# Deeper weight buffers, six weight tiles ternarised on ScalarE and GpSimd, and the transposes ahead of the closing matmuls

## The chip, the cores and the metric

One Trainium2 chip, 8 cores, one program on all of them. Each core takes one of the eight batch elements: 4096 tokens of 2048 features. The metric is the device time in microseconds of the slowest core.

## What is computed

The reference, cut to what matters (x is 8 x 4096 x 2048, the feed-forward weight 2048 x 2048, Wa and Wb 64 x 2048):

```python
xn = _layernorm(x)
a = tanh(einsum('btd,sd->bts', xn, Wa) + ba);  b = tanh(... Wb ... + bb)
h_t = a_t * h_{t-1} + b_t                     # scan over the 4096 tokens
attn = xn + einsum('bts,ds->btd', hs, Wout) + bout
scale = mean(abs(weight))
w_t = clip(round(weight / (scale + 1e-10)), -1, 1)
ffn = einsum('bsi,oi->bso', xn, w_t * scale) + bias
return x + attn + ffn
```

## The kernel before

There are two stages and a loop, and each engine has one instruction stream, written out by hand. Semaphores alone set the order between the engines.

**First stage, the mean of |weight|.** SyncE loads the weight in 16 tiles of 128 rows (1 MiB each, L177) into the two halves of `wtile`. VectorE reduces each to `wpart` (L294) and adds it to `acc`. The load of tile j waits until the reduction of tile j-2 is done (`s_wabs`). When all 16 are summed, a few small instructions on VectorE and TensorE make the threshold `thr128` and its negative `nthr128`.

**Second stage, the ternary weight.** The scale is not known before, so the same 16 tiles are loaded again, from GpSimd's queue (L547) into the two halves of `outb`; the first two loads are issued at the very start, and the load of tile j waits for `s_tern` of tile j-2. For each tile VectorE makes `g_sb` = (w >= thr) (L330) and `wbn` = (w <= -thr) - g (L335), which is minus the ternary weight, in bf16, and counts `s_tern`. TensorE transposes it in 16 blocks into `ptr` (L449, two groups of 8), and ScalarE copies each group into `w_rhs` (L224). After its last load GpSimd issues 16 small DMAs (`wocv` row 64, L552), and then computes the layernorm's inverse standard deviation for x tiles 0 and 1 in `chain(0)` and `chain(1)` (L563 to L597, 21 operations on 128 x 1 tiles). VectorE makes the sums for these chains in `sums_sqs` (L347, L349).

**The loop** runs over 32 tiles of 128 tokens. In tile k TensorE does: the a/b projection `pab` (L474, L479), 64 feed-forward matmuls into `pffn` (L491, L494, then L502, L506), 4 matmuls that add the scanned state and the biases (L516 to L522, here called the closing matmuls), and the 16 transposes of the next tile's `xnb` into `ptr` (L529, L534). ScalarE copies `ptr` to `xnT` in two halves (L274, L278), applies tanh, makes `xnb` (L256) and `hsbe` (L265). VectorE scans (L369), evicts `pffn` in two halves (L380, L386) into `outb`, and makes `vv` (L396). The first feed-forward matmul of tile k+1 waits for the first eviction of tile k (`s_ev`). GpSimd runs chain(k+2) and stores the result.

The buffers that the change uses twice are `vv`, `outb`, `sqscr` and `xnT`: in the stages ahead of the loop, `vv`, `xnT` and `sqscr` stand empty.

Of the kernel before, what the change touches and what calls it, by code (L numbers as in the profile page):

```python
# [25 lines left out]
def build():  # L26
# [14 lines left out]
    with ExitStack() as est:  # L41
# [240 lines left out]
        def _(vector):  # L282
# [5 lines left out]
            vector.scalar_tensor_tensor(cneg[:, :], bo16[:, :], -1.0, bi16[:, :],  # L288
                                        OP.mult, OP.subtract).then_inc(s_cvecv, 1)
            for j in range(NW):  # L290
                sl = j % 2
                vector.wait_ge(s_wl[sl], 16 * (j // 2 + 1))
                vector.drain()
                vector.reduce_sum(wpart[:, j:j + 1],  # L294
                                  wtile[:, sl * D:(sl + 1) * D],
                                  axis=AX.X, apply_absolute_value=True
                                  ).then_inc(s_wabs, 1)
                vector.drain()
                if j == 0:
                    vector.tensor_copy(acc[:, 0:1], wpart[:, 0:1])  # L300
                else:
                    vector.tensor_tensor(acc[:, sl:sl + 1],
                                         acc[:, 1 - sl:2 - sl],
                                         wpart[:, j:j + 1], OP.add)
            vector.drain().then_inc(s_acc, 16)  # L305
            vector.wait_ge(s_psum1, 1)
# [16 lines left out]
            vector.tensor_copy(negs128[:, :], spare[:, 3:4])  # L323
            vector.tensor_copy(invs64[:, :], spare[0:64, 4:5])
            vector.drain().then_inc(s_thr, 1)
            for j in range(NW):
                sl = j % 2
                vector.wait_ge(s_wlb[sl], 16 * (j // 2 + 1))
                vector.drain()
                vector.tensor_scalar(g_sb[:, :], outb[:, sl * D:(sl + 1) * D],  # L330
                                     thr128[:, :], None, OP.is_ge)
                if j >= 2:
                    vector.wait_ge(s_wtr, 2 * j - 2)
                vector.drain()  # L334
                vector.scalar_tensor_tensor(wbn[:, sl * D:(sl + 1) * D],  # L335
                                            outb[:, sl * D:(sl + 1) * D],
                                            nthr128[:, :], g_sb[:, :],
                                            OP.is_le, OP.subtract
                                            ).then_inc(s_tern, 1)
# [23 lines left out]
            for k in range(NT):  # L363
# [39 lines left out]
        def _(tensor):  # L403
# [60 lines left out]
            for k in range(NT):  # L464
# [59 lines left out]
                if k < NT - 1:
                    j = k + 1
                    jo = (j % 2) * D
# [10 lines left out]
                    ins.then_inc(s_tr, 1)  # L537

        @block.gpsimd
        def _(g):  # L540
            g.memset(magic[:, :], MAGIC)
            g.memset(two_i[:, :], 2)
            for j in range(NW):
                if j >= 2:
                    g.wait_ge(s_tern, j - 1)
                sl = j % 2
                g.dma_start(out=outb[:, sl * D:(sl + 1) * D],  # L547
                            in_=wf_d[128 * j:128 * (j + 1), :]
                            ).then_inc(s_wlb[sl], 16)
# [92 lines left out]
```

## Time and profile before

| | us |
|---|---|
| median of 2 runs | 795.6 (795.29 to 795.9) |
| the profiled execution | 793.31 |
| its span on the slowest core (core 5) | 791.8 |
| spans of the 8 cores | 786.2 to 791.8 |

The span runs from the first to the last instruction of a core. Of core 5, the last reduction of the first stage starts at 93.4 us, the second stage's first VectorE pass at 100.5 us, its last transposes at 181.7 us, the first `xnb` of the loop at 197.7 us, and the loop's matmuls run from 202.2 us to the end, 18.17 us for each tile. The profiled execution took 1.5 us more than its span and 2.3 us less than the median of the runs.

### The profile page before, as it was taken

What the parts mean: (1) busy time and instruction counts of PE and PEld (TensorE: products, weight loads), DVE (VectorE), ACT (ScalarE), POOL (GpSimd) and SP (SyncE); (2) the same over time, 40 slices, a digit from 0 to 9 for tenths busy, and PEclk for the clock granted to TensorE, in tenths of its full rate; (3) what the DMA queues carried; (4) which work ended last, traced back from release to release, by engine and by line L of the source; (5) the groups of instructions that cost most, each with busy time, mean ns of one, the idle gap of its engine ahead of it and who ended that gap; (6) DMA issues with size and microseconds to landing.
All of it is one profiled execution on the core that took longest, in us unless ns stands there. A gap on an engine that the chain in (4) does not pass through costs nothing.

```text
span 791.8 us, 10797 instructions; the slowest of 8 cores (786.2 to 791.8 us)
## 1 busy us (share of the span) xinstructions
PE 581.3 (73%) x3548; PEld 306.4 (39%) x3548; DVE 387.8 (49%) x333; ACT 205.0 (26%) x234; POOL 209.2 (26%) x742
## 2 busy tenths in 40 slices
PE   0100033331899899999999998999999999998996
PEld 0100023221444444444444444444444444444442
DVE  0256577676345554444555445554445464455521
ACT  1300033342322323223222223323232222223220
POOL 0000011144404233332223333323332323333310
PEclk9999999999999999999999999999999999999998
DMA  8876535550122333333332333233333332332321
GB/s 188 279 249 227 199 136 187 209 212 1 54 107 107 108 108 112 127 134 129 139 107 107 107 107 108 107 110 129 134 129 139 107 107 107 107 107 107 108 87 73
DMA packets 17069, 102.99 MB, mean 130 GB/s; under 512 B 4566, under 2 KB 4598, under 8 KB 4598
## 3 DMA queue, kind: packets, MB, share of 16 engines
q1 hardware_dynamic: 9590, 51.96, 21.3%
q0 software_dynamic: 7424, 50.34, 16.4%
q8 instruction: 29, 0.48, 0.2%
q14 instruction: 26, 0.21, 0.1%
HBM read 68.73 MB, written 33.55 MB: 129 GB/s over the span
## 4 chain that ended last, share of the span: by engine, by line
PE 64%; DMA 13%; ACT 6%; DVE 6%; ACTq 3%; issue 3%; DVEq 2%; POOLq 1%; SPq 0%; POOL 0%
PE pffn L491 14%; PE pffn L494 14%; PE pffn L506 14%; PE pffn L502 14%; DMA wtile<-wf 7%; DMA outb<-wf 5%; ACT xnT L278 4%; ACTq L277 3%; DVE wpart L294 3%; PE pab L479 3%; DVE wbn L335 2%; PE ptr L529 2%; DMA bi<-bias 1%; DVEq L334 1%; ACT xnT L274 1%
## 5 line engine op out<-in xcount | busy, mean ns | idle before, releaser
L491 PE MATMUL pffn<-w_rhs,xnT 128*128 128x512 bf16 x512 | 194.8, 380 | 0.0
L494 PE MATMUL pffn<-w_rhs,xnT 128*128 128x512 bf16 x512 | 194.8, 380 | 0.0
L502 PE MATMUL pffn<-w_rhs,xnT 128*128 128x512 bf16 x512 | 194.0, 379 | 0.0
L506 PE MATMUL pffn<-w_rhs,xnT 128*128 128x512 bf16 x512 | 194.0, 379 | 0.0
L347 DVE TENSOR_REDUCE sums<-sx 128x1 f32<-128x2048 f32 x32 | 73.2, 2286 | 152.8 <-DMA sx<-x 152.6
L274 ACT COPY xnT<-ptr 128x1024 bf16<-128x1024 bf16 x31 | 31.4, 1012 | 331.3 <-PE ptr L529 321.1
L380 DVE SCALAR_TENSOR_TENSOR outb<-pffn,negs,vv 128x1024 f32<-128x1024 f32 x32 | 41.1, 1284 | 122.1 <-PE pffn L518 122.1
L563 POOL TENSOR_SCALAR mm_<-sums 128x1 f32<-128x1 f32 x32 | 9.8, 307 | 270.3 <-DVE sqscr L349 263.0
L256 ACT ACTIVATE xnb<-sx,nmr,yr 128x2048 bf16<-128x2048 f32 x31 | 64.9, 2094 | 41.6 <-POOLq L597 41.1
L502 PEld LDWEIGHTS pffn<-w_rhs,xnT 128*128 128x128 bf16 x512 | 50.1, 98 | 60.5
L506 PEld LDWEIGHTS pffn<-w_rhs,xnT 128*128 128x128 bf16 x512 | 50.1, 98 | 60.4
L349 DVE SCALAR_TENSOR_TENSOR sqscr<-sx 128x2048 f32<-128x2048 f32 x32 | 73.0, 2282 | 0.0
L491 PEld LDWEIGHTS pffn<-w_rhs,xnT 128*128 128x128 bf16 x512 | 50.3, 98 | 57.1 <-issue 0.8
L494 PEld LDWEIGHTS pffn<-w_rhs,xnT 128*128 128x128 bf16 x512 | 50.3, 98 | 57.1 <-issue 0.8
L449 PE MATMUL ptr<-sidn,wbn 128*128 128x128 bf16 x256 | 29.8, 309 | 54.0 <-DVE wbn L335 54.0
L294 DVE TENSOR_REDUCE wpart<-wtile 128x1 f32<-128x2048 f32 x16 | 36.6, 2286 | 39.9 <-DMA wtile<-wf 39.6
L547 POOL DMA_DIRECT2D outb<-wf x16 | 11.6, 726 | 159.7 <-DVE wbn L335 159.2
L449 PEld LDWEIGHTS ptr<-sidn,wbn 128*128 128x128 bf16 x256 | 26.0, 143 | 58.0 <-issue 58.0
L479 PE MATMUL pab<-xnT,wab 128*128 128x128 bf16 x512 | 39.9, 222 | 10.3 <-ACT xnT L278 10.3
L224 ACT COPY w_rhs<-ptr 128x1024 bf16<-128x1024 bf16 x32 | 32.4, 1012 | 51.9 <-PE ptr L449 50.5
L426 PE MATMUL spare<-onescol,acc 128*1 128x1 f32 x2 | 0.2, 163 | 59.6 <-DVEq L305 59.6
L396 DVE TENSOR_SCALAR vv<-sx,p1r,nmr 128x2048 f32<-128x2048 f32 x31 | 41.8, 1347 | 3.4 <-issue 0.4
(95 smaller groups left out, 579.0 us busy)
## 6 DMA issues: line engine op xcount, KB each, us to landing
sx<-x SPq DMA_DIRECT2D x32, 1024.0 KB, 6.5
y<-outb POOLq DMA_DIRECT2D x32, 1024.0 KB, 6.6
outb<-wf POOLq DMA_DIRECT2D x16, 1024.0 KB, 5.7
wtile<-wf SPq DMA_DIRECT2D x16, 1024.0 KB, 5.7
wasb<-wa SPq DMA_DIRECT2D x1, 512.0 KB
wosb<-wout SPq DMA_DIRECT2D x16, 32.0 KB, 7.4
wasb<-wb SPq DMA_DIRECT2D x1, 512.0 KB, 10.3
wocv<-cneg POOLq DMA_DIRECT2D x16, 0.2 KB, 1.9
```

The lines of the kernel that those rows point to most:

```text
L256: scalar.activation(xnb[:, jsl * D:(jsl + 1) * D], sx[:, jsl * D:(jsl + 1) * D], AF.Identity, bias=nmr[:, jsl:jsl + 1], scale=yr[:, jsl:js ...
L294: vector.reduce_sum(wpart[:, j:j + 1], wtile[:, sl * D:(sl + 1) * D], axis=AX.X, apply_absolute_value=True).then_inc(s_wabs, 1)
L347: vector.reduce_sum(sums[:, jsl:jsl + 1], sx[:, jsl * D:(jsl + 1) * D], axis=AX.X)
L349: vector.scalar_tensor_tensor(sqscr[:, :], sx[:, jsl * D:(jsl + 1) * D], 1.0, sx[:, jsl * D:(jsl + 1) * D], OP.mult, OP.mult, accum_out=sq ...
L380: vector.scalar_tensor_tensor(outb[:, ksl * D:ksl * D + 1024], pffn[:, 0:1024], negs128[:, :], vv[:, ksl * D:ksl * D + 1024], OP.mult, OP. ...
L396: vector.tensor_scalar(vv[:, jsl * D:(jsl + 1) * D], sx[:, jsl * D:(jsl + 1) * D], p1r[:, jsl:jsl + 1], nmr[:, jsl:jsl + 1], OP.mult, OP.a ...
L449: ins = tensor.transpose(ptr[:, 128 * c:128 * (c + 1)], wbn[:, sl * D + 128 * c:sl * D + 128 * (c + 1)], sidn[:, :])
L479: ins = tensor.matmul(pab[:, :], wab[:, 128 * c:128 * (c + 1)], xnT[:, xo + 128 * c:xo + 128 * (c + 1)], start=False, stop=(c == NCH - 1))
L491: tensor.matmul(pffn[:, 0:512], lhs, w_rhs[:, 2048 * c:2048 * c + 512], start=st_, stop=False)
L494: tensor.matmul(pffn[:, 512:1024], lhs, w_rhs[:, 2048 * c + 512:2048 * c + 1024], start=st_, stop=False)
L502: tensor.matmul(pffn[:, 1024:1536], lhs, w_rhs[:, 2048 * c + 1024:2048 * c + 1536], start=st_, stop=False)
L506: ins = tensor.matmul(pffn[:, 1536:2048], lhs, w_rhs[:, 2048 * c + 1536:2048 * c + 2048], start=st_, stop=False)
```

## The change

It has four parts.

1. **First stage**: four buffers in place of two (`wtile` and `vv`), so the load of tile j waits for the reduction of tile j-4.
2. **Second stage, tiles 0 to 9**: three buffers in place of two (`outb` and `sqscr`), still on VectorE.
3. **Second stage, tiles 10 to 15**: VectorE's two passes are replaced by two passes of `sign` on ScalarE, sign(w - thr) and sign(w + thr), into the two halves of `xnT`, and two on GpSimd, the sum of the halves into `g_sb` and that times -0.5 into `wbn`. TensorE waits for GpSimd (`s_acp`) in place of `s_tern`. VectorE's sums of x tile 0 wait until the signs of tile 14 are done (`s_sgn2` 5), since they write `sqscr`.
4. **Loop**: TensorE's transposes of the next tile stand ahead of the four closing matmuls.

The core of the diff (GpSimd's stream is written out tile by tile; one of its six pieces stands for all):

```diff
             for j in range(NW):
-                if j >= 2:
-                    sync.wait_ge(s_wabs, j - 1)
-                sl = j % 2
-                sync.dma_start(out=wtile[:, sl * D:(sl + 1) * D],
+                if j >= 4:
+                    sync.wait_ge(s_wabs, j - 3)
+                sl = j % 4
+                buf = wtile if sl < 2 else vv
+                so = (sl % 2) * D
+                sync.dma_start(out=buf[:, so:so + D],
...
             for j in range(NW):
+                if j >= 10:
+                    sl = j % 3
+                    buf = outb if sl < 2 else sqscr
+                    so = (sl % 2) * D if sl < 2 else 0
+                    scalar.wait_ge(s_wlb[sl], 16 * (j // 3 + 1))
+                    scalar.wait_ge(s_thr, 1)
+                    if j - 10 >= 1:
+                        scalar.wait_ge(s_acp, j - 10)
+                    scalar.drain()
+                    scalar.sign(xnT[:, 0:D], buf[:, so:so + D],
+                                bias=nthr128[:, :])
+                    scalar.drain()
+                    scalar.sign(xnT[:, D:2 * D], buf[:, so:so + D],
+                                bias=thr128[:, :]).then_inc(s_sgn2, 1)
                 for grp in range(2):
                     scalar.wait_ge(s_wtr, 2 * j + grp + 1)
...
-            for j in range(NW):
-                sl = j % 2
-                vector.wait_ge(s_wlb[sl], 16 * (j // 2 + 1))
+            for j in range(10):
+                sl = j % 3
+                buf = outb if sl < 2 else sqscr
+                so = (sl % 2) * D if sl < 2 else 0
+                vector.wait_ge(s_wlb[sl], 16 * (j // 3 + 1))
...
                 vector.wait_ge(s_x[jsl], 16 * (j // 2 + 1))
+                if j == 0:
+                    vector.wait_ge(s_sgn2, 5)
...
-                    tensor.wait_ge(s_tern, j + 1)
+                    if j < 10:
+                        tensor.wait_ge(s_tern, j + 1)
+                    else:
+                        tensor.wait_ge(s_acp, j - 10 + 1)
...
+            g.wait_ge(s_sgn2, 12 - 9)
...
+            g.drain()
+            g.tensor_tensor(g_sb[:, :], xnT[:, 0:D], xnT[:, D:2 * D], OP.add)
+            g.wait_ge(s_wtr, 2 * 12 - 2)
+            g.drain()
+            g.tensor_scalar(wbn[:, (12 % 2) * D:(12 % 2 + 1) * D],
+                            g_sb[:, :], -0.5, None, OP.mult).then_inc(s_acp, 1)
```

In the loop, the block of four closing matmuls with its waits moves from ahead of the transposes to behind them, word for word. TensorE's stream at the end of x tile 0 before:

```order
L506 MATMUL pffn<-w_rhs,xnT 128x512
L516 MATMUL pffn<-wocv,hsbe 128x512
L518 MATMUL pffn<-wocv,hsbe 128x512
L520 MATMUL pffn<-wocv,hsbe 128x512
L522 MATMUL pffn<-wocv,hsbe 128x512
L529 MATMUL ptr<-sidn,xnb 128x128 x8
L534 MATMUL ptr<-sidn,xnb 128x128 x8
L474 MATMUL pab<-sonr,babr 128x128
L479 MATMUL pab<-xnT,wab 128x128 x16
```

and the same place of the changed kernel:

```order
L537 MATMUL pffn<-w_rhs,xnT 128x512
L547 MATMUL ptr<-sidn,xnb 128x128 x8
L552 MATMUL ptr<-sidn,xnb 128x128 x8
L561 MATMUL pffn<-wocv,hsbe 128x512
L563 MATMUL pffn<-wocv,hsbe 128x512
L565 MATMUL pffn<-wocv,hsbe 128x512
L567 MATMUL pffn<-wocv,hsbe 128x512
L505 MATMUL pab<-sonr,babr 128x128
L510 MATMUL pab<-xnT,wab 128x128 x16
```

The four closing matmuls now stand between the transposes and the projection that reads what ScalarE copies from them.

GpSimd's stream in the second stage of the changed kernel, from the load of tile 12 on, with its waits (before, 16 loads were followed by the 16 small DMAs and nothing else):

```order
L701 DMA outb<-wf 128x2048 [waits s_tern]
L708 TENSOR_TENSOR g_sb<-xnT 128x2048 [waits s_sgn2,s_tern]
L711 TENSOR_SCALAR wbn<-g_sb 128x2048 [waits s_wtr]
L720 DMA outb<-wf 128x2048 [waits s_sgn2]
L727 TENSOR_TENSOR g_sb<-xnT 128x2048 [waits s_sgn2]
L730 TENSOR_SCALAR wbn<-g_sb 128x2048 [waits s_wtr]
```

Two passes over 128 x 2048 stand in GpSimd's stream for each of six tiles, ahead of the small DMAs and the chains.

ScalarE's stream from `hsbe` on, of the changed kernel (before, it was 32 copies in a row):

```order
L225 CAST hsbe<-spare 1x128 [waits s_bc,s_thr]
L244 COPY w_rhs<-ptr 128x8x128 [waits s_wtr] x20
L236 ACTIVATE xnT<-outb,nthr 128x2048 [waits s_wlb1,s_thr]
L239 ACTIVATE xnT<-outb,thr 128x2048
L244 COPY w_rhs<-ptr 128x8x128 [waits s_wtr] x2
L236 ACTIVATE xnT<-sqscr,nthr 128x2048 [waits s_wlb2,s_thr,s_acp]
L239 ACTIVATE xnT<-sqscr,thr 128x2048
```

The signs of a tile stand behind the copies of the tile before it.

## Rows read from the trace of the kernel before

**Rows 1.** The page's chain that ended last: share of the span by engine

```profile
PE 64%; DMA 13%; ACT 6%; DVE 6%; ACTq 3%; issue 3%; DVEq 2%; POOLq 1%; SPq 0%; POOL 0%
```

**Rows 2.** Windows, core 5: busy us by engine, TensorE clock, DMA share, GB/s

```profile
19.00:31.00 12.00, 0.53 (x12) 0.40 (x10) 0.00 (x0) 2.91 (x2) 0.00 (x0) 1.00 0.99 306
30.00:96.00 66.00, 2.89 (x32) 2.55 (x32) 39.12 (x32) 4.86 (x6) 0.00 (x0) 1.00 0.69 238
```

**Rows 3.** Timeline of the first stage: start, duration, engine, line, [idle before, releaser]

```profile
31.27 2.29 DVE L294 TENSOR_REDUCE wpart<-wtile 128x1 f32<-128x2048 f32 x1 [15.82 <-DMA wtile<-wf]
33.88 2.29 DVE L294 TENSOR_REDUCE wpart<-wtile 128x1 f32<-128x2048 f32 x1
...
93.40 2.29 DVE L294 TENSOR_REDUCE wpart<-wtile 128x1 f32<-128x2048 f32 x1 [0.79 <-DMA wtile<-wf]
```

**Rows 4.** Timeline of the second stage, tiles 0 and 1, and VectorE's next start

```profile
100.47 1.29 DVE L330 TENSOR_SCALAR g_sb<-outb,thr 128x2048 f32<-128x2048 f32 x1 [0.24 <-issue]
101.84 2.35 DVE L335 SCALAR_TENSOR_TENSOR wbn<-outb,nthr,g_sb 128x2048 bf16<-128x2048 f32 x1
104.29 1.29 DVE L330 TENSOR_SCALAR g_sb<-outb,thr 128x2048 f32<-128x2048 f32 x1
...
104.45 1.86 PE L449 MATMUL ptr<-sidn,wbn 128*128 128x128 bf16 x16 [4.73 <-DVE wbn L335]
104.75 0.94 POOL L547 DMA_DIRECT2D outb<-wf  x1 [101.86 <-DVE wbn L335]
105.59 2.10 ACT L224 COPY w_rhs<-ptr 128x1024 bf16<-128x1024 bf16 x2 [4.96 <-PE ptr L449]
...
110.81 1.29 DVE L330 TENSOR_SCALAR g_sb<-outb,thr 128x2048 f32<-128x2048 f32 x1 [2.81 <-DMA outb<-wf]
```

**Rows 5.** Timeline: a small TENSOR_SCALAR on VectorE and one on GpSimd

```profile
96.68 0.14 DVE L311 TENSOR_SCALAR thr<-scale_s 1x1 f32<-1x1 f32 x1
...
191.17 0.21 POOL L568 TENSOR_SCALAR msq<-msq 128x1 f32<-128x1 f32 x1 [0.16 <-issue]
```

**Rows 6.** L552 by itself (min/median/max ns); timeline from the small DMAs to the first xnb; and mm_ of a loop tile

```profile
L552 POOL DMA_DIRECT2D wocv<-cneg x16: 484/484/1444, 172.5 to 181.4; - x16
...
172.51 9.41 POOL L552 DMA_DIRECT2D wocv<-cneg  x16
...
185.91 0.08 DVE L349 DVE_READ_ACCUMULATOR sqscr<-sx 128x1 f32 x1
...
188.88 1.78 POOL L563 TENSOR_SCALAR mm_<-sums 128x1 f32<-128x1 f32 x1 [6.96 <-issue]
...
197.71 2.09 ACT L232 ACTIVATE xnb<-sx,nmr,yr 128x2048 bf16<-128x2048 f32 x1 [12.81 <-POOLq L597]
...
417.24 0.08 DVE L349 DVE_READ_ACCUMULATOR sqscr<-sx 128x1 f32 x1
...
417.78 0.23 POOL L563 TENSOR_SCALAR mm_<-sums 128x1 f32<-128x1 f32 x1 [8.79 <-DVE sqscr L349]
```

**Rows 7.** Timeline of the loop, from the closing matmuls of one tile to the next

```profile
401.19 0.38 PE L516 MATMUL pffn<-wocv,hsbe 65*128 65x512 bf16 x1
...
402.01 1.28 DVE L380 SCALAR_TENSOR_TENSOR outb<-pffn,negs,vv 128x1024 f32<-128x1024 f32 x1 [2.88 <-PE pffn L518]
402.06 0.61 PE L529 MATMUL ptr<-sidn,xnb 128*128 128x128 bf16 x8
...
402.86 1.01 ACT L274 COPY xnT<-ptr 128x1024 bf16<-128x1024 bf16 x1 [10.18 <-PE ptr L529]
...
403.95 1.01 ACT L278 COPY xnT<-ptr 128x1024 bf16<-128x1024 bf16 x1
...
404.02 0.21 PE L474 MATMUL pab<-sonr,babr 1*128 1x128 bf16 x1 [0.90 <-ACT xnT L274]
...
405.11 0.61 PE L479 MATMUL pab<-xnT,wab 128*128 128x128 bf16 x8 [0.32 <-ACT xnT L278]
...
405.55 0.38 PE L491 MATMUL pffn<-w_rhs,xnT 128*128 128x512 bf16 x1
```

More of the change, by code:

```diff
@@ L542, in _ @@
             g.memset(two_i[:, :], 2)
[L543 to L549, printed above, removed]
+            if 0 >= 3 and 0 - 3 < 10:
+                g.wait_ge(s_tern, 0 - 2)
+            elif 0 >= 3:
+                g.wait_ge(s_sgn2, 0 - 12)
@@ new lines, in _ @@
+            sl, = [0 % 3]
+            buf = outb if sl < 2 else sqscr
+            so = (sl % 2) * D if sl < 2 else 0
+            g.dma_start(out=buf[:, so:so + D],
+                        in_=wf_d[128 * 0:128 * (0 + 1), :]
+                        ).then_inc(s_wlb[sl], 16)
+            if 1 >= 3 and 1 - 3 < 10:
+                g.wait_ge(s_tern, 1 - 2)
+            elif 1 >= 3:
+                g.wait_ge(s_sgn2, 1 - 12)
+            sl, = [1 % 3]
+            buf = outb if sl < 2 else sqscr
@@ new lines, in _ @@
+            so = (sl % 2) * D if sl < 2 else 0
+            g.dma_start(out=buf[:, so:so + D],
+                        in_=wf_d[128 * 1:128 * (1 + 1), :]
+                        ).then_inc(s_wlb[sl], 16)
+            if 2 >= 3 and 2 - 3 < 10:
+                g.wait_ge(s_tern, 2 - 2)
+            elif 2 >= 3:
+                g.wait_ge(s_sgn2, 2 - 12)
+            sl, = [2 % 3]
+            buf = outb if sl < 2 else sqscr
+            so = (sl % 2) * D if sl < 2 else 0
+            g.dma_start(out=buf[:, so:so + D],
+                        in_=wf_d[128 * 2:128 * (2 + 1), :]
+                        ).then_inc(s_wlb[sl], 16)
@@ new lines, in _ @@
+            if 3 >= 3 and 3 - 3 < 10:
+                g.wait_ge(s_tern, 3 - 2)
+            elif 3 >= 3:
+                g.wait_ge(s_sgn2, 3 - 12)
+            sl, = [3 % 3]
+            buf = outb if sl < 2 else sqscr
+            so = (sl % 2) * D if sl < 2 else 0
+            g.dma_start(out=buf[:, so:so + D],
+                        in_=wf_d[128 * 3:128 * (3 + 1), :]
+                        ).then_inc(s_wlb[sl], 16)
+            if 4 >= 3 and 4 - 3 < 10:
+                g.wait_ge(s_tern, 4 - 2)
+            elif 4 >= 3:
+                g.wait_ge(s_sgn2, 4 - 12)
@@ new lines, in _ @@
+            sl, = [4 % 3]
+            buf = outb if sl < 2 else sqscr
+            so = (sl % 2) * D if sl < 2 else 0
+            g.dma_start(out=buf[:, so:so + D],
+                        in_=wf_d[128 * 4:128 * (4 + 1), :]
+                        ).then_inc(s_wlb[sl], 16)
+            if 5 >= 3 and 5 - 3 < 10:
+                g.wait_ge(s_tern, 5 - 2)
+            elif 5 >= 3:
+                g.wait_ge(s_sgn2, 5 - 12)
+            sl, = [5 % 3]
+            buf = outb if sl < 2 else sqscr
@@ new lines, in _ @@
+            if 7 >= 3 and 7 - 3 < 10:
+                g.wait_ge(s_tern, 7 - 2)
+            elif 7 >= 3:
+                g.wait_ge(s_sgn2, 7 - 12)
+            sl, = [7 % 3]
+            buf = outb if sl < 2 else sqscr
+            so = (sl % 2) * D if sl < 2 else 0
+            g.dma_start(out=buf[:, so:so + D],
+                        in_=wf_d[128 * 7:128 * (7 + 1), :]
+                        ).then_inc(s_wlb[sl], 16)
+            if 8 >= 3 and 8 - 3 < 10:
+                g.wait_ge(s_tern, 8 - 2)
+            elif 8 >= 3:
+                g.wait_ge(s_sgn2, 8 - 12)
@@ new lines, in _ @@
+            sl, = [8 % 3]
+            buf = outb if sl < 2 else sqscr
+            so = (sl % 2) * D if sl < 2 else 0
+            g.dma_start(out=buf[:, so:so + D],
+                        in_=wf_d[128 * 8:128 * (8 + 1), :]
+                        ).then_inc(s_wlb[sl], 16)
+            if 9 >= 3 and 9 - 3 < 10:
+                g.wait_ge(s_tern, 9 - 2)
+            elif 9 >= 3:
+                g.wait_ge(s_sgn2, 9 - 12)
+            sl, = [9 % 3]
+            buf = outb if sl < 2 else sqscr
@@ new lines, in _ @@
+            if 11 >= 3 and 11 - 3 < 10:
+                g.wait_ge(s_tern, 11 - 2)
+            elif 11 >= 3:
+                g.wait_ge(s_sgn2, 11 - 12)
+            sl, = [11 % 3]
+            buf = outb if sl < 2 else sqscr
+            so = (sl % 2) * D if sl < 2 else 0
+            g.dma_start(out=buf[:, so:so + D],
+                        in_=wf_d[128 * 11:128 * (11 + 1), :]
+                        ).then_inc(s_wlb[sl], 16)
+            if 12 >= 3 and 12 - 3 < 10:
+                g.wait_ge(s_tern, 12 - 2)
+            elif 12 >= 3:
+                g.wait_ge(s_sgn2, 12 - 12)
@@ new lines, in _ @@
+            sl, = [14 % 3]
+            buf = outb if sl < 2 else sqscr
+            so = (sl % 2) * D if sl < 2 else 0
+            g.dma_start(out=buf[:, so:so + D],
+                        in_=wf_d[128 * 14:128 * (14 + 1), :]
+                        ).then_inc(s_wlb[sl], 16)
+            g.wait_ge(s_sgn2, 12 - 9)
+            if 12 == 10:
+                g.wait_ge(s_tern, 10)
+            g.drain()
+            g.tensor_tensor(g_sb[:, :], xnT[:, 0:D], xnT[:, D:2 * D], OP.add)
+            g.wait_ge(s_wtr, 2 * 12 - 2)
@@ new lines, in _ @@
+            g.drain()
+            g.tensor_scalar(wbn[:, (12 % 2) * D:(12 % 2 + 1) * D],
+                            g_sb[:, :], -0.5, None, OP.mult).then_inc(s_acp, 1)
+            if 15 >= 3 and 15 - 3 < 10:
+                g.wait_ge(s_tern, 15 - 2)
+            elif 15 >= 3:
+                g.wait_ge(s_sgn2, 15 - 12)
+            sl, = [15 % 3]
+            buf = outb if sl < 2 else sqscr
+            so = (sl % 2) * D if sl < 2 else 0
+            g.dma_start(out=buf[:, so:so + D],
+                        in_=wf_d[128 * 15:128 * (15 + 1), :]
+                        ).then_inc(s_wlb[sl], 16)
```

145 lines of the change are left out of this document (121 added, 24 removed).

## Prediction

> **What bounds the kernel now.** I read the chain of work that ended last first. TensorE holds 64% of it and the loads of the two weight passes 13% [rows 1]: the loop is a TensorE loop, and what lies ahead of it is a chain of loads, VectorE and GpSimd work with TensorE nearly idle. So I costed three stretches apart. In the **first stage** (to 96 us) the windows show the DMA engines 0.69 busy at 238 GB/s [rows 2] while VectorE waits for loads. In the **second stage** the timeline shows VectorE taking 3.82 us a tile (100.47 to 104.29) for two tiles and then waiting 2.81 us for a load [rows 4]. In the **loop** TensorE is dense but for one place: after the transposes it waits 0.90 us for ScalarE's first copy and 0.32 us for its second [rows 7].
>
> **First stage, four buffers.** Between the waits nothing but loads is missing, so with four in flight the DMA engines or VectorE set the pace. VectorE alone would start a tile every 2.61 us (31.27 to 33.88) [rows 3]. The DMA engines moved 238 GB/s at a share of 0.69, so some 345 GB/s when full; 1 MiB is then 3.04 us. That is slower than VectorE and sets the pace. The third `outb` load at the start is 1 MiB more ahead of the first weight tile: it lands at 31.2 + 3.04 = 34.2 instead of 31.2, and the sixteenth 15 x 3.04 = 45.6 later, at 79.8, in place of 93.3 [rows 3]: **-13.5 us**. Bounds: at the 306 GB/s that the full engines gave at 19 to 31 us [rows 2] (with small transfers among them), 3.43 us a tile, -7; at VectorE's own pace, with the extra load hidden, -23, of which I keep -19. I take the middle, as the window that it comes from holds these same loads. The Trainium skill (DMA: Bandwidth & Descriptors, Specifications) gives a limit of about 358 GB/s for a core whose neighbour on the HBM stack streams too; by it a tile takes 2.93 us and this term would be -15; no run here shows it yet.
>
> **Second stage, tiles 0 to 9.** Three buffers give a load two VectorE tiles, 7.64 us, from the end of the tile that frees the buffer. It now takes 6.6 us from there (104.19 to 110.81 [rows 4]), so the waits of 2.81 go and VectorE runs at 3.82 us: tile 9 is done 38.1 us after the first pass began. Its transposes and copies follow: from VectorE's end at 104.19 to ScalarE's end at 105.59 + 2.10 = 107.69 it is 3.5 us [rows 4]. ScalarE is free at +41.6 us.
>
> **Tiles 10 to 15** are where a pipeline becomes a ring. ScalarE's signs of tile j+1 stand behind its copies of tile j, these wait for TensorE, that for GpSimd, and GpSimd for the signs of tile j. Nothing overlaps. One turn, step by step:
> - two signs: no row shows `sign`; the nearest is ScalarE's pass of the same shape and types with a bias per row, 2.09 [rows 6], and 0.08 before each: 4.36;
> - to GpSimd: from 417.32 to 417.78 it took 0.46 after VectorE [rows 6];
> - GpSimd's two passes, P;
> - a drain between them, 0.16 as in its chain [rows 5];
> - to TensorE, transposes, copies: 3.5.
> So a turn is 8.48 + P. **P has no row.** GpSimd has only 128 x 1 operations here. From below, two passes as VectorE does them, 2.35 + 1.29 = 3.6 [rows 4]. In the middle, GpSimd's small TENSOR_SCALAR against VectorE's, 0.21 to 0.14, is 1.5 times [rows 5]; 1.5 x (2.35 + 2.35) = 7.0. From above, one of them also stands behind a VectorE pass, as mm_ did, 1.78 us for one column where a loop tile has 0.23 [rows 6], so at most one pass of 2.35 more: 9.4. I take 7.0, the row that is at least this engine's. The Trainium skill (GPSIMD Engine Reference, Elementwise side-by-side) has 4497 ns for a two-input add of 2048 columns on this engine, and its engine selection calls one-input passes roughly line-rate; with VectorE's slower pass for the latter P would be 6.9 and the sum the same. That rule speaks against the part: it calls GpSimd the wrong place for such work. No row here shows it.
>
> A turn is then 15.5 us, where VectorE alone took 5.2 a tile. Six turns are 92.8 us, and the ring ends with GpSimd's last pass, 3.5 us before the last copy: at 41.6 + 92.8 - 3.5 = +130.9.
>
> **What is queued behind it on GpSimd.** The 16 small DMAs and chain(0). Before, the DMAs ran beside VectorE's last tiles and cost nothing; now that cover is gone, as nothing else goes on. They took 9.41 us together, with VectorE's passes beside them [rows 6]; without, I take 7.8, the median of a single issue (484 ns) sixteen times [rows 6]. The chain then starts after 0.4 and lasts 7.1 (188.88 to 197.5, less the 1.55 by which its first operation was longer than in a loop tile) [rows 6]. The x sums are long done: they wait only for the signs of tile 14. So `xnb` can start at 130.9 + 7.8 + 0.4 + 7.1 + 0.2 = +146.4, against 197.71 - 100.47 = +97.2 before: **+49.2 us**. One more item: before, GpSimd's first real operation came 2.89 us after its sums were ready (185.99 to 188.88), in the loop 0.46 (417.32 to 417.78) [rows 6]. If it is the price of a first use it is paid at tile 10 now: **+2.4**, or nothing. Other first-use costs, such as ScalarE's table for `sign`, lie in the range. Loads are hidden in a turn of 15 us. TensorE, VectorE and SyncE have nothing queued that could use the time.
>
> **The loop.** Before, ScalarE's copies start 0.8 us after the transposes (402.06 to 402.86) and all waits hang on that. The transposes now start where L516 stood, at 401.19 and not 402.06: 0.87 us earlier. The copies end 0.87 earlier, at 403.0 and 404.1. TensorE has the closing matmuls in between, busy to 402.95, so the projection's first half starts at 403.15, its second at 404.24, and the next feed-forward matmul at 404.68 instead of 405.55 [rows 7]. What could be late next is the eviction, as the closing matmuls end 0.90 later: it starts 0.82 after L516's start (401.19 to 402.01); these four now start at 402.09, so it starts at 402.91 and ends at 404.19, 0.5 before it is needed. VectorE still had 2.88 us idle before it [rows 7]; 2.0 remain. So 31 x 0.87 = **-26.8 us**, and this is the safest term.
>
> **The sum.** 793.3 (the profiled execution) - 13.5 + 49.2 + 2.4 - 26.8 = 804.6. The runs' median lies 2.3 above the profiled one: **807 us**, 1.4% slower. A measurement here can tell some 2%, or 16 us, from no change.
>
> **Rivals.**
> - *GpSimd's passes are cheap.* Each us of P counts six times. At P = 3.6 the time is 807 - 20 = 787, and the change is not slower below P = 5.1. For it: the small operations differ little. Against: the ratio of 1.5. Chance 0.15.
> - *They are dear* (P = 9.4, or sign costs more, or first uses): 807 + 14 = 821. It counts as slower by 2% from P = 7.8. Chance 0.22.
> - *The eviction comes late in the loop.* With 0.5 us of margin, a semaphore's delay or a held-up VectorE would eat it; if half the 0.87 is lost, 807 + 13 = 820. Chance 0.07.
> - *The four buffers do not do what they say*, because eight cores fill the HBM: a gain of 7 in place of 13.5, 813. Chance 0.08.
> - A rule on the port that VectorE and GpSimd share would hold up GpSimd in tiles 14 and 15, while VectorE does the x sums: two passes of 2.35 at most [rows 4], 4.7 us, of which the long mm_ is a sign [rows 6]; the sum would be 811. Its chance is within the dear case. The Trainium skill (SBUF — State Buffer, Who interferes with whom) states it for VectorE instructions with two SBUF inputs.
> - My forecast, P between 5.5 and 7.8: 798 to 812. Chance 0.48.
>
> **How the numbers follow.** The bounds of P alone give 787 to 821, the first stage adds -6 to +7. Leaving out about one in ten at each end, the range is 790 to 823. Faster by over 2% (below 780) needs the cheap P and a full -19 in the first stage, and still lacks some: 0.04. Slower by over 2% (above 811.5): most of the dear case and of the late eviction, half of the full HBM and a little of mine: 0.36. Within: 0.60.
>
> **What would show it.** First stage: the last reduction starts near 80 us. Second: VectorE's passes every 3.8 us with no wait for loads, then ScalarE's pairs of signs every 15 to 16 us, with TensorE, ScalarE and GpSimd taking turns; from the last GpSimd pass to the first `xnb` some 15 us; `xnb` at 100.5 - 13.5 + 146.4 + 2.4 = 236 us. Loop: 17.30 us a tile in place of 18.17, with a wait of about 0.2 us before L505. I am wrong if GpSimd's rows for 128 x 2048 add up to anything but 6 to 8 us, or if ScalarE and GpSimd overlap where I see a ring.

## The result, and the profile after

The changed kernel takes **819.1 us** (median of 9 runs, 818.7 to 820.6) against 793.0 for the kernel before in the same comparison: a ratio of **1.032** (95% interval 1.031 to 1.034). It is slower. I had forecast 807 in a range of 790 to 823. Some executions of a kernel on this chip are some per cent slower at a lower clock, whatever the kernel (one of the four of e1, of e2 and of e3), and the ratios leave them out.

The profiled execution's slowest core is core 4, with a span of 818.6 us against 791.8: +26.8. Three starting points cut both spans into the same stretches: the first ternary pass on VectorE, the first `xnb` on ScalarE, and the end.

| stretch | before | after | difference | predicted |
|---|---|---|---|---|
| start to the first ternary pass | 100.47 | 88.17 | -12.3 | -13.5 |
| from there to the first `xnb` | 97.24 | 163.69 | +66.4 | +49.2 + 2.4 |
| from there to the end | 594.1 | 566.7 | -27.4 | -26.8 |

A profile shows the slowest core, and the cores differ by some us in when their first weight tile lands; where that matters, the median of the eight cores is given below. For the first row it is 99.3 before and 86.7 after, -12.7. Two of the three terms came out as worked out, and the one in the middle was 15 us larger. The page of the changed kernel, its chain that ended last by engine (before: [rows 1]):

```profile
PE 60%; ACT 9%; POOL 8%; DMA 7%; DVE 4%; ACTq 4%; issue 3%; SPq 2%; DVEq 2%; POOLq 1%
```

GpSimd had 0% of the chain and now has 8%, DMA fell from 13% to 7%, and ScalarE rose from 6% to 9%. The page's row of slices shows where the others stand still:

```profile
PE   0100341110005999999999999999999999999996
DVE  0278791000503264544555545545445455455431
POOL 1000124644584233342233432334332334323320
```

One slice is 20.5 us. From the seventh slice to the twelfth (about 123 to 246 us) TensorE has 0 to 1 tenths, and VectorE, past the end of tile 9, nothing but one burst, while GpSimd works. That is the stretch of tiles 10 to 15.

**The first stage** answers to [rows 2, 3]. Windows of the changed kernel, core 4 (busy us of TensorE, its weight loads, VectorE, ScalarE and GpSimd, then the granted clock, the DMA share and GB/s):

```profile
30.00:83.00 53.00, 2.89 (x32) 2.55 (x32) 38.57 (x31) 6.11 (x6) 0.00 (x0) 1.00 0.92 314
88.00:127.00 39.00, 16.91 (x146) 14.80 (x147) 36.38 (x20) 18.47 (x19) 8.98 (x9) 1.00 0.69 222
127.00:235.00 108.00, 11.08 (x96) 9.62 (x94) 11.81 (x6) 36.16 (x24) 60.61 (x17) 1.00 0.13 46
```

The DMA engines are 0.92 busy at 314 GB/s where they were 0.69 at 238. Its reductions, first and last, in the timeline:

```profile
35.20 2.29 DVE L316 TENSOR_REDUCE wpart<-wtile 128x1 f32<-128x2048 f32 x1 [20.43 <-DMA wtile<-wf]
...
81.11 2.29 DVE L316 TENSOR_REDUCE wpart<-vv 128x1 f32<-128x2048 f32 x1
```

Fifteen tiles took 45.9 us, 3.06 each, as the estimate of 3.04 said. The first came 3.9 us later than before on these two cores, and 2.5 us later by the medians (31.5 and 34.0); it is put down to the third early load, and e6 bears that out.

**Tiles 0 to 9** run at VectorE's pace: the second window above has VectorE 36.4 of 39 us busy, and its one wait for a load was 0.56 us. **Tiles 10 to 15** are a ring. One turn in the timeline of the changed kernel (TensorE, ScalarE, GpSimd), from the end of tile 10 to the end of tile 11:

```profile
145.50 1.87 PE L480 MATMUL ptr<-sidn,wbn 128*128 128x128 bf16 x16 [16.75 <-POOL wbn L711]
146.65 2.10 ACT L244 COPY w_rhs<-ptr 128x1024 bf16<-128x1024 bf16 x2 [12.37 <-PE ptr L480]
148.83 2.00 ACT L236 ACTIVATE xnT<-sqscr,nthr 128x2048 bf16<-128x2048 f32 x1
150.90 2.00 ACT L239 ACTIVATE xnT<-sqscr,thr 128x2048 bf16<-128x2048 f32 x1
153.22 4.04 POOL L727 TENSOR_TENSOR g_sb<-xnT 128x2048 f32<-128x2048 bf16 x1 [7.40 <-ACT xnT L239]
157.43 5.36 POOL L730 TENSOR_SCALAR wbn<-g_sb 128x2048 bf16<-128x2048 f32 x1 [0.17 <-issue]
...
163.04 1.87 PE L480 MATMUL ptr<-sidn,wbn 128*128 128x128 bf16 x16 [15.67 <-POOL wbn L730]
```

The rows follow one another: each has its start just behind the end of the one above it (but for the two copies, which begin when the first eight transposes are done). TensorE idles 15.7 us, ScalarE 11 to 12, GpSimd 7.4. A turn, the time from one tile's transposes to the next tile's, is 163.04 - 145.50 = 17.54 us. GpSimd's two passes are 9.40 of it, 4.04 and 5.36.

**The loop** answers to [rows 7]. TensorE, ScalarE and VectorE at a tile's end:

```profile
411.50 0.61 PE L547 MATMUL ptr<-sidn,xnb 128*128 128x128 bf16 x8
411.94 0.61 PE L552 MATMUL ptr<-sidn,xnb 128*128 128x128 bf16 x8
412.30 1.01 ACT L294 COPY xnT<-ptr 128x1024 bf16<-128x1024 bf16 x1 [8.40 <-PE ptr L547]
412.39 0.38 PE L561 MATMUL pffn<-wocv,hsbe 65*128 65x512 bf16 x1
...
413.21 1.28 DVE L408 SCALAR_TENSOR_TENSOR outb<-pffn,negs,vv 128x1024 f32<-128x1024 f32 x1 [2.70 <-PE pffn L563]
...
413.45 0.21 PE L505 MATMUL pab<-sonr,babr 1*128 1x128 bf16 x1
...
414.54 0.61 PE L510 MATMUL pab<-xnT,wab 128*128 128x128 bf16 x8 [0.32 <-ACT xnT L298]
```

The wait of 0.90 us ahead of the projection is gone, that of 0.32 ahead of its second half is still there, and the eviction ends at 414.5, before the next feed-forward matmul, which starts at 414.98. A tile takes 17.30 us (this projection starts at 396.15, 413.45 and 430.75) in place of 18.17. VectorE still has 2.70 us of idle time ahead of the eviction.

### The profile page after: what moved, and what is told of

It reads as the page before. It is cut to its first block, busy times and chain, and to the rows that moved or that the text cites. A ratio compares the mean times of both kernels' runs of the same rounds, so it can differ in the third digit from the quotient of the medians.

```text
span 818.6 us, 10840 instructions; the slowest of 8 cores (813.6 to 818.6 us)
## 1 busy us (share of the span) xinstructions
PE 581.0 (71%) x3548; PEld 303.7 (37%) x3548; DVE 368.7 (45%) x321; ACT 229.0 (28%) x246; POOL 270.0 (33%) x754
## 4 chain that ended last, share of the span: by engine, by line
PE 60%; ACT 9%; POOL 8%; DMA 7%; DVE 4%; ACTq 4%; issue 3%; SPq 2%; DVEq 2%; POOLq 1%
PE pffn L522 14%; PE pffn L525 14%; PE pffn L533 14%; PE pffn L537 13%; DMA wtile<-wf 6%; ACT xnT L298 4%; ACTq L297 3%; PE pab L510 3%; PE ptr L547 2%; DVE wpart L316 2%; ACT xnT L239 1%; ACT xnT L236 1%; SPq L169 1%; DVE wbn L358 1%; ACT xnT L294 1%
## 5 line engine op out<-in xcount | busy, mean ns | idle before, releaser
L408 DVE SCALAR_TENSOR_TENSOR outb<-pffn,negs,vv 128x1024 f32<-128x1024 f32 x32 | 41.1, 1284 | 120.4 <-PE pffn L563 116.5
L374 DVE SCALAR_TENSOR_TENSOR sqscr<-sx 128x2048 f32<-128x2048 f32 x32 | 75.8, 2370 | 0.0
L510 PE MATMUL pab<-xnT,wab 128*128 128x128 bf16 x512 | 39.9, 222 | 10.1 <-ACT xnT L298 10.1
L414 DVE SCALAR_TENSOR_TENSOR outb<-pffn,negs,vv 128x1024 f32<-128x1024 f32 x32 | 41.1, 1283 | 3.0
L844 POOL DMA_DIRECT2D y<-outb x32 | 21.0, 656 | 53.4 <-DVE outb L414 34.0
L510 PEld LDWEIGHTS pab<-xnT,wab 128*128 128x128 bf16 x512 | 29.8, 98 | 17.2 <-issue 14.6
```

The lines of the kernel that those rows point to most:

```text
L374: vector.scalar_tensor_tensor(sqscr[:, :], sx[:, jsl * D:(jsl + 1) * D], 1.0, sx[:, jsl * D:(jsl + 1) * D], OP.mult, OP.mult, accum_out=sq ...
L408: vector.scalar_tensor_tensor(outb[:, ksl * D:ksl * D + 1024], pffn[:, 0:1024], negs128[:, :], vv[:, ksl * D:ksl * D + 1024], OP.mult, OP. ...
L414: vector.scalar_tensor_tensor(outb[:, ksl * D + 1024:ksl * D + 2048], pffn[:, 1024:2048], negs128[:, :], vv[:, ksl * D + 1024:ksl * D + 2048],
L510: ins = tensor.matmul(pab[:, :], wab[:, 128 * c:128 * (c + 1)], xnT[:, xo + 128 * c:xo + 128 * (c + 1)], start=False, stop=(c == NCH - 1))
```

## The experiments

All ratios are to the kernel before, run on the same chip in the same comparison; the changed kernel's is 1.032.

**e1: part 3 undone.** VectorE does all 16 tiles, with three buffers.

```diff
-                    scalar.sign(xnT[:, 0:D], buf[:, so:so + D],
-                                bias=nthr128[:, :])
-                    scalar.drain()
-                    scalar.sign(xnT[:, D:2 * D], buf[:, so:so + D],
-                                bias=thr128[:, :]).then_inc(s_sgn2, 1)
...
-            for j in range(10):
+            for j in range(NW):
...
-            g.tensor_tensor(g_sb[:, :], xnT[:, 0:D], xnT[:, D:2 * D], OP.add)
...
-            g.tensor_scalar(wbn[:, (10 % 2) * D:(10 % 2 + 1) * D],
-                            g_sb[:, :], -0.5, None, OP.mult).then_inc(s_acp, 1)
```

Expected: 

> The changed kernel with part 3 undone: tiles 10 to 15 are ternarised on VectorE like tiles 0 to 9, three buffers for all 16. Theory (the loss is the ring of ScalarE, GpSimd and TensorE): VectorE needs 16 x 3.82 = 61.1 us for all tiles, then the x sums 4.5, GpSimd's start 2.9, its chain 8.7 and 0.2, so the first xnb comes 77.4 us after the first VectorE pass and not 163.7: 819 - 86 = 733 us. Rival (the small DMAs and first uses on GpSimd, or the busier loads, cost the time, not the ring): 785 or more.

Measured: 737.9 us, ratio **0.926** (0.921 to 0.930); 793 x 0.926 is 734, and the theory had said 733. The first ternary pass begins at 92.28 and the first `xnb` at 170.16, so this stretch takes 77.9 us instead of 163.7. VectorE in the timeline:

```profile
96.10 1.28 DVE L339 TENSOR_SCALAR g_sb<-outb,thr 128x2048 f32<-128x2048 f32 x1
97.46 2.35 DVE L344 SCALAR_TENSOR_TENSOR wbn<-outb,nthr,g_sb 128x2048 bf16<-128x2048 f32 x1
99.91 1.29 DVE L339 TENSOR_SCALAR g_sb<-sqscr,thr 128x2048 f32<-128x2048 f32 x1
```

It takes 3.81 us a tile and waits for no load in any of the 16. The stretch starts 4.1 us later than in the changed kernel's profile because this core's first weight tile came late (its first reduction at 39.9); over the eight cores the median start is 87.4 against 86.7. The whole loss, and more, is part 3; the other three parts together make the kernel 7% faster.

**e2: part 4 undone.** The closing matmuls stand ahead of the transposes again.

```diff
+                tensor.wait_ge(s_hsb, k + 1)
...
+                tensor.matmul(pffn[:, 1536:2048], hsbe[:, :], wocv[:, 1536:2048],
+                              start=False, stop=True).then_inc(s_mix, 1)
                 if k < NT - 1:
                     j = k + 1
...
-                tensor.wait_ge(s_hsb, k + 1)
...
-                tensor.matmul(pffn[:, 1536:2048], hsbe[:, :], wocv[:, 1536:2048],
-                              start=False, stop=True).then_inc(s_mix, 1)
```

Expected: 

> The changed kernel with part 4 undone: the four closing matmuls ahead of the transposes again. Theory (each tile's projection then waits 0.87 us longer for ScalarE's copies): 819 + 31 x 0.87 = 846 us, 18.17 us a tile. Rival (something else of the change made the loop faster, such as where the buffers stand): 819 us.

Measured: 850.0 us, ratio **1.066** (1.062 to 1.070), or 0.034 more than the changed kernel, which is 27 us. The old wait is back in the timeline of TensorE:

```profile
405.69 0.21 PE L505 MATMUL pab<-sonr,babr 1*128 1x128 bf16 x1 [0.90 <-ACT xnT L294]
...
423.85 0.21 PE L505 MATMUL pab<-sonr,babr 1*128 1x128 bf16 x1 [0.90 <-ACT xnT L294]
```

18.16 us lie between the two. The order of TensorE's stream alone is worth the 27 us: 793 x 1.066 is 845, and the theory had said 846.

**e6: part 1 undone**, two weight buffers in the first stage.

```diff
-                if j >= 4:
-                    sync.wait_ge(s_wabs, j - 3)
-                sl = j % 4
+                if j >= 2:
+                    sync.wait_ge(s_wabs, j - 1)
+                sl = j % 2
```

Expected: 

> The changed kernel with part 1 undone: two buffers in the first stage. Theory (the loads in flight set the pace there): the last reduction starts near 93.4 + 3 for the third early load of the second stage, and the time is 819 + 12 to 15, a ratio of 1.048 to 1.052 to the kernel before. Rival (the 12 us came from elsewhere): 1.032.

Measured: 837.7 us, ratio **1.053** (1.051 to 1.055), 16 us more than the changed kernel and just above the expected 1.048 to 1.052. The first ternary pass begins at 105.12 in this profile instead of 88.17; by the medians of the eight cores at 102.6 instead of 86.7. So inside the change the four buffers are worth 16 us. Against the kernel before this one starts its second stage 3.3 us later (102.6 and 99.3), and its first reduction too (34.8 and 31.5): with two buffers the third early load costs that, and the net gain of the stage was 12 to 13.

**e3: one GpSimd pass fewer.** The factor -0.5 goes into ScalarE's copy of tiles 10 to 15.

```diff
-            g.tensor_tensor(g_sb[:, :], xnT[:, 0:D], xnT[:, D:2 * D], OP.add)
             g.wait_ge(s_wtr, 2 * 12 - 2)
             g.drain()
-            g.tensor_scalar(wbn[:, (12 % 2) * D:(12 % 2 + 1) * D],
-                            g_sb[:, :], -0.5, None, OP.mult).then_inc(s_acp, 1)
+            g.tensor_tensor(wbn[:, (12 % 2) * D:(12 % 2 + 1) * D],
+                            xnT[:, 0:D], xnT[:, D:2 * D],
+                            OP.add).then_inc(s_acp, 1)
...
-                    scalar.copy(
+                    scalar.activation(
...
+                        AF.Identity, bias=0.0,
+                        scale=(1.0 if j < 10 else -0.5),
```

Expected: 

> The changed kernel with one GpSimd pass fewer for each of tiles 10 to 15: the sum of the signs goes to wbn at once, and the factor -0.5 is the scale of ScalarE's copy of these tiles. Theory (a ring, each us of GpSimd counts six times): six times 5.36 + 0.17, and 1.85 more for tile 14, is 35 us: 784 us, a turn of 12.0 us. Rival (ScalarE's signs and copies, or the loads, would be the bound once GpSimd is faster): 800 us or more.

Measured: 788.2 us, ratio **0.989** (0.985 to 0.992), which is 784 on the scale of 793. GpSimd in its timeline:

```profile
150.33 4.04 POOL L731 TENSOR_TENSOR wbn<-xnT 128x2048 bf16<-128x2048 bf16 x1 [7.61 <-ACT xnT L239]
...
162.49 4.03 POOL L750 TENSOR_TENSOR wbn<-xnT 128x2048 bf16<-128x2048 bf16 x1 [7.60 <-ACT xnT L239]
```

A turn is 12.16 us, 5.4 less, and GpSimd idles 7.6 us in it, where it idled 7.4. It is a ring: what one member saves, the turn saves, six times.

**e4: the ring opened.** All passes stay, but ScalarE makes the signs of tile j+1 ahead of the copies of tile j, into `xnb` for odd tiles.

```diff
+            def signs(j):
...
+                dst = xnT if j % 2 == 0 else xnb
...
+                if j - 10 >= 2:
+                    scalar.wait_ge(s_acp, j - 11)
...
             for j in range(NW):
-                if j >= 10:
...
+                if 9 <= j < NW - 1:
+                    signs(j + 1)
                 for grp in range(2):
```

Expected: 

> The changed kernel with all its passes, but ScalarE makes the signs of tile j+1 ahead of the copies of tile j, into xnb for odd tiles, so that a pipeline is possible. Theory (nothing overlaps because of the order on ScalarE and the one sign buffer): GpSimd alone sets the turn, 4.04 + 0.17 + 5.36 and some 0.6 for an issue and the start, 10.2 us in place of 17.55 for five tiles: -37, 782 us. Rival (GpSimd is slowed down by the others' work beside it, or the turn is bound by its own issue and drains): 800 us or more.

Measured: 799.0 us, ratio **1.003** (1.001 to 1.005). That is 23 us less than the changed kernel and not 37: the direction is right, the theory of GpSimd's turn was not whole. GpSimd in its timeline:

```profile
140.55 5.38 POOL L715 TENSOR_SCALAR wbn<-g_sb 128x2048 bf16<-128x2048 f32 x1 [0.17 <-issue]
145.88 0.61 POOL L724 DMA_DIRECT2D outb<-wf  x1
...
151.99 4.04 POOL L731 TENSOR_TENSOR g_sb<-xnb 128x2048 f32<-128x2048 bf16 x1 [5.50 <-issue]
...
194.17 4.16 POOL L778 TENSOR_TENSOR g_sb<-xnT 128x2048 f32<-128x2048 bf16 x1 [0.16 <-issue]
...
204.02 4.05 POOL L787 TENSOR_TENSOR g_sb<-xnb 128x2048 f32<-128x2048 bf16 x1 [0.16 <-issue]
```

So the order on ScalarE and the one sign buffer did make the ring (the two were changed together, and these runs don't part them). The last turn, with no load in it, is 204.02 - 194.17 = 9.85 us, as GpSimd's own work allows. The turn with a load issued in it has 5.50 us of idle time that no engine explains: the signs of tile 11 were done at 137.9. The load was issued at 145.88 and landed 5.9 us later, at 151.8, and the pass began at 151.99. The other two such turns look the same (landings 5.2 and 5.4 us after the issue, idle times 4.79 and 5.35). The first pass of tile 10 waits in the same way, behind the load of tile 12: on the eight cores that load landed 5.4 to 7.5 us after its issue, and the pass began 6.1 to 8.2 us after it, on each core 0.63 to 0.73 behind the landing.

**e9: those three loads from SyncE.**

```diff
+            for j in range(13, NW):
+                sync.wait_ge(s_sgn2, j - 12)
+                sync.dma_start(out=buf[:, so:so + D],
+                               in_=wf_d[128 * j:128 * (j + 1), :]
+                               ).then_inc(s_spl[j - 13], 16)
...
-            g.dma_start(out=buf[:, so:so + D],
-                        in_=wf_d[128 * 13:128 * (13 + 1), :]
-                        ).then_inc(s_wlb[sl], 16)
```

Expected: 

> The opened ring (e4), with the loads of tiles 13, 14 and 15 issued from SyncE instead of GpSimd. In e4 three turns took 15.7, 14.9 and 15.5 us, each with a load issued ahead of the first pass, and the turn without one 9.9; the pass began 5 to 6 us after the issue, though its signs were long done. Theory (a 1 MiB load in GpSimd's queue keeps GpSimd itself from its next pass for 5 us): these three turns fall to 9.9, -16 us, a ratio of 0.983 to the kernel before against e4's 1.003. Rival (GpSimd waits for something else there, such as ScalarE's signs or transposes of the tile before): 1.003 as in e4.

Measured: 786.9 us, ratio **0.989** (0.987 to 0.991). The three turns fell as expected:

```profile
148.92 4.05 POOL L733 TENSOR_TENSOR g_sb<-xnb 128x2048 f32<-128x2048 bf16 x1 [0.16 <-issue]
153.13 5.37 POOL L736 TENSOR_SCALAR wbn<-g_sb 128x2048 bf16<-128x2048 f32 x1 [0.16 <-issue]
158.66 4.05 POOL L742 TENSOR_TENSOR g_sb<-xnT 128x2048 f32<-128x2048 bf16 x1 [0.16 <-issue]
...
178.48 5.98 POOL L760 TENSOR_TENSOR g_sb<-xnT 128x2048 f32<-128x2048 bf16 x1 [0.50 <-issue]
184.62 7.22 POOL L763 TENSOR_SCALAR wbn<-g_sb 128x2048 bf16<-128x2048 f32 x1 [0.16 <-issue]
```

9.74 us lie between the first and the third row. From the first ternary pass to the first `xnb` it took 126.5 us in this profile, against 141.4 in e4's, and by the medians of the eight cores 126.0 against 139.2: -13, of the -16 expected; the two passes at 178 us, which stood beside VectorE's sums, gave some back. In time it was 11 us (0.989 against 1.003, expected 0.983). So a load in GpSimd's own queue does keep GpSimd from its next pass. That the pass followed the landing from core to core in e4, within 0.1 us while the landing moved by 2, speaks for a wait until the load has landed; that GpSimd itself is at work on the load until then isn't excluded by these runs.

**e5: the sum of the signs in bf16** instead of fp32.

```diff
-            g.tensor_tensor(g_sb[:, :], xnT[:, 0:D], xnT[:, D:2 * D], OP.add)
+            g.tensor_tensor(xnb[:, 0:D], xnT[:, 0:D], xnT[:, D:2 * D], OP.add)
...
-                            g_sb[:, :], -0.5, None, OP.mult).then_inc(s_acp, 1)
+                            xnb[:, 0:D], -0.5, None, OP.mult).then_inc(s_acp, 1)
```

Expected: 

> The changed kernel with the sum of the signs kept in bf16 (in xnb) between GpSimd's two passes, instead of fp32. If the fp32 operands or the change of type make the TENSOR_SCALAR slow, it falls well under 5.36 us and the time by six times that; if GpSimd's cost goes by elements and instruction alone, TENSOR_TENSOR stays at 4.04 and TENSOR_SCALAR at 5.36, and the time at a ratio of 1.032.

Measured once: 824.3 us, 1.037 times the median of the kernel before, where 1.032 was expected. The core that the profile shows had its first weight tile late (first reduction at 39.25; on the other seven at 31.8 to 35.6), and the median span of the eight cores, 817.6, is 1.5 above the changed kernel's 816.1. GpSimd in its timeline:

```profile
157.85 4.04 POOL L727 TENSOR_TENSOR xnb<-xnT 128x2048 bf16<-128x2048 bf16 x1 [7.41 <-ACT xnT L239]
162.06 5.36 POOL L730 TENSOR_SCALAR wbn<-xnb 128x2048 bf16<-128x2048 bf16 x1 [0.17 <-issue]
```

Neither the output type of the first pass nor the input type of the second matters: 4.04 and 5.36 as with fp32 between them.

**e7: VectorE's sums later**, when GpSimd's six tiles are done.

```diff
                 if j == 0:
-                    vector.wait_ge(s_sgn2, 5)
+                    vector.wait_ge(s_acp, 6)
```

Expected: 

> The changed kernel, but VectorE's sums of x tile 0 wait until GpSimd's sixth tile is done, so that they stand beside the small DMAs and not beside GpSimd's passes of tile 14. Theory (VectorE's squaring pass and GpSimd's pass hold each other up): GpSimd's pass of tile 14 falls from 7.21 to 5.36 us, VectorE's squaring passes from 4.06 and 3.33 to 2.28, the first xnb comes 1.9 us earlier, as the sums of tile 0 take less than the small DMAs. Rival (the pass of tile 14 is long for another reason): it stays at 7.2.

Measured once: 819.1 us against 794.9. In the changed kernel, VectorE's squaring passes and GpSimd's passes of tile 14 stood side by side:

```profile
206.09 4.05 POOL L774 TENSOR_TENSOR g_sb<-xnT 128x2048 f32<-128x2048 bf16 x1 [7.87 <-ACT xnT L239]
208.22 4.06 DVE L374 SCALAR_TENSOR_TENSOR sqscr<-sx 128x2048 f32<-128x2048 f32 x1
210.30 7.21 POOL L777 TENSOR_SCALAR wbn<-g_sb 128x2048 bf16<-128x2048 f32 x1 [0.16 <-issue]
214.60 3.33 DVE L374 SCALAR_TENSOR_TENSOR sqscr<-sx 128x2048 f32<-128x2048 f32 x1
```

and in e7 neither has company:

```profile
210.57 5.36 POOL L777 TENSOR_SCALAR wbn<-g_sb 128x2048 bf16<-128x2048 f32 x1 [0.16 <-issue]
```

with VectorE's squaring passes at 2.28. So the two hold each other up, and it cost GpSimd 1.85 us once. It wasn't so for every pair: GpSimd's sum at 206.09 kept its 4.05 us beside the first squaring pass, and there VectorE's pass alone was longer. On the core that the profile of e7 shows, the stretch to the first `xnb` got shorter by 0.4 only (163.3 against 163.7), as its tiles 4 and 8 of the second stage waited 0.7 and 1.5 us for their loads. By the medians of the eight cores the stretch is 161.4 us against 163.3: the 1.9 us of the theory. One run of the whole doesn't resolve that in its time.

**e11: what the experiments point to.** e1, with VectorE's sums and GpSimd's chains of x tiles 0 and 1 ahead of the weight work, and `xnb` of tile 0 ahead of the copies. The sums use `g_sb` as scratch; GpSimd's chains stand behind its three early loads.

```diff
+            sums_sqs(0)
+            sums_sqs(1)
             for j in range(NW):
                 sl = j % 4
...
+                if j == 3:
+                    chain(0)
+                    chain(1)
                 if j >= 3:
                     g.wait_ge(s_tern, j - 2)
```

Expected: 

> e1 (all tiles on VectorE, three buffers) with VectorE's sums and GpSimd's chains of x tiles 0 and 1 ahead of the weight work, and xnb of tile 0 ahead of the copies. Theory (after the last ternary tile the path still runs through sums, chain and xnb, 21 us to the first projection; with them ahead 7 us are left; VectorE's 9 us of sums cost up to 5 in the first stage, where the loads set the pace): -9 to -14 us against e1, a ratio to the kernel before of 0.908 to 0.914. Rival (the first stage is as much VectorE's as the loads', so the sums only move): 0.925 as e1.

Measured: 722.9 us, ratio **0.908** (0.906 to 0.910). It beats both kernels. The last ternary pass ends at 152.67, and the rest of the path is short:

```profile
150.32 2.35 DVE L362 SCALAR_TENSOR_TENSOR wbn<-outb,nthr,g_sb 128x2048 bf16<-128x2048 f32 x1
...
154.07 2.10 ACT L235 COPY w_rhs<-ptr 128x1024 bf16<-128x1024 bf16 x2 [1.71 <-PE ptr L460]
156.42 1.01 PE L468 MATMUL ptr<-sidn,xnb 128*128 128x128 bf16 x8 [1.63 <-ACT w_rhs L235]
...
158.72 0.26 PE L485 MATMUL pab<-sonr,babr 1*128 1x128 bf16 x1 [0.44 <-ACT xnT L243]
```

6.1 us from there to the first projection, where e1 needed 21.2 (153.5 to 174.69). The first ternary pass came at 91.01, no later than in e1's profile; by the medians of the eight cores it came at 88.0 against 87.4, so VectorE's 9 us of sums cost the first stage under 1.

## Why the prediction was right or wrong

**First stage: right.** -12.3 for -13.5 (-12.7 by the medians). The pace was 3.06 us a tile for 3.04; what was off by about a microsecond on the profiled core was the start, 3.9 us later for 3.0. e6 shows the buffers as the cause.

**Tiles 0 to 9: right.** The copies of tile 9 ended at 130.13, 42.0 us after the first pass; predicted were 41.6.

**The ring: the mechanism was right, the size of P was off.** The step that failed is "I take 7.0, the row that is at least this engine's". P was 4.04 + 5.36 = 9.40. Each pass had been put at 1.5 times a VectorE pass, 3.5 us. The sum of the signs was 0.5 us over that, and most of the miss is the one-input pass, 1.8 us over: the ratio of two 128 x 1 operations said little about 2048 columns. That 9.4 was also the upper bound is luck. The bound was 7.0 and a wait for one VectorE pass, and in tiles 10 to 13, where P was 9.40 to 9.42, VectorE did nothing. The rest of the turn was good to 0.35 us: 17.54 - 9.40 = 8.14 for the predicted 8.48, the signs being 2.00 each and not 2.09 and GpSimd's start 0.32 behind them and not 0.46. Of the 15 us that the stretch was longer than forecast, the five turns between the first and the sixth took 89.7 us instead of 77.4 (+12.3), of which 1.85 is the collision of e7; the passes of the sixth +2.4; tile 10's first pass began 47.5 us into the stretch instead of 46.4 (+1.1: the copies of tile 9 ended 0.4 later, and the pass began 1.36 us behind its signs, where the next two began 0.32 behind theirs; what held it there is open); the +2.4 that I had added apart for a first use is to be taken off; the stretch from the last pass to `xnb` was 16.9 instead of 15.5 (+1.4), since GpSimd's chain began 1.90 us behind the small DMAs and not 0.4:

```profile
234.89 7.77 POOL L790 DMA_DIRECT2D wocv<-cneg  x16
...
244.56 0.22 POOL L801 TENSOR_SCALAR mm_<-sums 128x1 f32<-128x1 f32 x1 [1.90 <-issue]
```

The 7.8 for the DMAs without VectorE beside them was right. (Two signs at 2.09 + 0.08 are 4.34, not 4.36; over six turns that is 0.1 us.)

The sentence on the Trainium skill (GPSIMD Engine Reference, Elementwise side-by-side, and Engine selection) would have given 6.9 for P and missed as well: its 4.5 us for the two-input add, measured in fp32, is near the 4.04 measured here from bf16, but the one-input pass is not at line rate here, it is the slower of the two at 5.36. Its general rule, not to use GpSimd for such work, is what these runs bear out.

**The first use: wrong.** At most the 1.0 us at tile 10 could be one. The row that the term came from is no first use either. In e11 the same `mm_` is GpSimd's first operation behind its memsets and three early loads, and it took 0.22 us, half a microsecond behind the sums:

```profile
30.71 0.08 DVE L305 DVE_READ_ACCUMULATOR g_sb<-sx 128x1 f32 x1
31.32 0.22 POOL L562 TENSOR_SCALAR mm_<-sums 128x1 f32<-128x1 f32 x1 [27.90 <-DVE g_sb L305]
```

The 1.78 us of the kernel before (from 188.88 to 190.66) end with VectorE's second squaring pass, as the rival on the port had taken them:

```profile
188.29 2.28 DVE L349 SCALAR_TENSOR_TENSOR sqscr<-sx 128x2048 f32<-128x2048 f32 x1
```

Why this operation began 2.9 us behind its sums there, and again in e1, stays open.

**The loop: right.** -27.4 for -26.8, and e2 gives the same in time, 17.30 us a tile against 18.16. The eviction did not become late: it ended 0.5 us before it was needed, as forecast. VectorE's idle time ahead of it was 2.70 us, not the 2.0 forecast.

**The rivals.** "They are dear" (P = 9.4, 821 us, chance 0.22) is what happened, to 2 us. It lay in the range, but the likeliest case, within 2%, was not it, and slower by over 2% had 0.36. By the prediction's own sign, GpSimd's rows at "anything but 6 to 8 us", its reading of P was wrong; by its other sign, the ring, it was right. Part of the nearness is luck: the forecast started from a median of 795.6 for the kernel before, which was 793.0 in the comparison. As a change, +11.4 was forecast and +26.1 measured, 14.7 us more. The rivals of a late eviction and of an HBM that is full did not occur. The port's rule (the Trainium skill, SBUF — State Buffer, Who interferes with whom) held: squaring, a VectorE pass with two SBUF inputs, and GpSimd's second pass each grew by 1.8 us where they met, in the changed kernel and not in e7 (the second squaring pass by 1.05). It was worth 1.9 us of the 4.7 allowed.

## What to carry to other kernels

When work is spread over more engines, write down for one tile who waits for whom: if the same engine stands at two places of that circle, the passes add up instead of overlapping, and each microsecond counts once a tile; three of this change's parts gained 59 us and the fourth lost 85. An operation that the trace doesn't show at its size is the term to fear, and doubly so where it counts six times: measure it by itself first. Here even the upper bound was met only by chance. And look first for orders that cost nothing, such as other matmuls between a transpose and the consumer of its copy, or a stage's statistics made while the loads set the pace.

## What the runs showed of the hardware that I had not expected

- GpSimd's TENSOR_SCALAR over 128 x 2048 took 5.36 us, more than its TENSOR_TENSOR with 4.04, and neither changed when the tensor between them went from fp32 to bf16 (e5).
- A 1 MiB load issued from GpSimd's queue kept GpSimd's next pass back for about 5 us behind the issue, until 0.2 to 0.7 us after the load had landed (e4), and not when SyncE issued it (e9). In the changed kernel this was hidden in GpSimd's wait for the signs.
- Behind 16 small DMAs GpSimd's next operation came 1.9 us after the last issue had ended (the changed kernel, e4 and e9).
- In the kernel before, a small GpSimd operation that began beside VectorE's squaring pass lasted until that pass ended: 1.78 us, where a loop tile has 0.23.
- ScalarE's `sign` took 2.00 us over 128 x 2048, less than the 2.09 of its Identity with a bias and a scale per row.
